# Gated expert FFN written token-major, with the residual added by an identity matmul and the gate applied to weights on GpSimd

## The diff under test

The FFN matmul is turned around: a slice of `u2` is the stationary operand and the expert's weights are the moving one, so the product lands with tokens on the partitions, directly in bank 6; a second matmul into the same place, of a slice of `h` with the identity, adds the residual. GpSimd multiplies the expert's weights by the gate and adds the gated bias to `h`, one unit ahead. ScalarE's `ffn`, VectorE's `h2f` and the four transposes go. The first sequence of a unit is multiplied at the end of the body before, the second where the transposes stood; the next expert's weights are loaded after `h2T` instead of `ffn_y`.

```diff
--- before.py
+++ after.py
@@ -140,7 +140,6 @@
         gate = sb("gate", [P, B])
         gbias = sb("gbias", [P, B])
         wsel = [sb(f"wsel{i}", [P, BU, P]) for i in range(2)]
-        ffn = sb("ffn", [P, W])
 
         wqkav = sb("wqkav", [P, 4, P])
         bv = sb("bv", [P, P])
@@ -157,7 +156,6 @@
         rden = sb("rden", [P, BU, TPB])
 
         h3f = sb("h3f", [P, NT * P])
-        h2f = sb("h2f", [P, W])
         u3t = sb("u3t", [P, NT, P])
         ln = [{n: sb(f"ln{i}_{n}", [P, NT] + w)
                for n, w in (("stats", [6]), ("agg", [2]), ("log", []), ("rstd", []), ("shift", []))}
@@ -204,7 +202,7 @@
             conv_done h0 cen1 sq1 var1 std1 rstd1 u1_ready bu vin_ready scan_done state_ready y1 dterm h1
             cen2 sq2_ready var2 std2_ready rstd2_ready u2_ready msum_ready
             gate_pe gate_dve gate_act pick_ready wsel0 wsel1
-            ffn_y ffn_done h2 h2T h2_ready stats3 agg3 log3 rstd3 u3_normed u3T u3_ready
+            wsel_scaled h2T h2_ready stats3 agg3 log3 rstd3 u3_normed u3T u3_ready
             q_mm k_mm a_mm v_mm q_ready k_ready a_ready v_ready
             qs_ready lv1 lv2 lv4 lv8 lv16 lv32 lv64 lv128 diag_ready grown near_placed far_placed cross_placed
             av den_ready rden_ready h3
@@ -295,7 +293,7 @@
 
             def load_expert(k, par):
                 u = 2 * k + par
-                need(sp, "ffn_y", u - 1)
+                need(sp, "h2T", u - 1)
                 for b in range(BU):
                     e = sp.value_load(pick[0:1, bass.ds(u * BU + b, 1)], min_val=0, max_val=E - 1)
                     sp.dma_start(wsel[par][:, b, :], ins["we"][bass.ds(e, 1), :, :].rearrange("e d o -> (e d) o"))\
@@ -363,9 +361,22 @@
                 pool.memset(t[:, :], 0.0).then_inc(s["pads_ready"], 1)
             pool.wait_ge(s["pads_ready"], PADS)
 
+            def scale_weights(n):
+
+                pool.wait_ge(s[f"wsel{n % 2}"], 32 * (n // 2 + 1))
+                for b in range(BU):
+                    own = seg(h, n)[:, b * L:(b + 1) * L]
+                    at = n * BU + b
+                    pool.tensor_scalar(own, own, gbias[:, at:at + 1], None, ALU.add)
+                    own = wsel[n % 2][:, b, :]
+                    sc = pool.tensor_scalar(own, own, gate[:, at:at + 1], None, ALU.mult)
+                sc.then_inc(s["wsel_scaled"], 1)
+
             def body(u, par):
                 z = u - 4
                 zp = par
+                if live(u + 1):
+                    scale_weights(u + 1)
                 if live(z):
 
                     need(pool, "h3", z + 1)
@@ -395,6 +406,8 @@
 
             pool.wait_ge(s["prefilled"], 16 * FILLS)
             last_slot = pool.to_reg(E * CAP - 1)
+            pool.wait_ge(s["gate_dve"], 4)
+            scale_weights(0)
             units(pool, body, 4)
 
 
@@ -505,12 +518,18 @@
             pe.wait_ge(s["pads_ready"], PADS)
             pe.wait_ge(s["route_bf"], 2)
 
-            def expert_ffn(n):
-                pe.wait_ge(s[f"wsel{n % 2}"], 32 * (n // 2 + 1))
-                for b in range(BU):
-                    mm = pe.matmul(bk[0][:, b * L:(b + 1) * L], wsel[n % 2][:, b, :],
-                                   u2[:, bass.ds(n * W + b * L, L)], start=True, stop=True)
-                mm.then_inc(s["ffn_y"], 1)
+            def expert_ffn(n, b):
+
+                need(pe, "wsel_scaled", n + 1)
+                if b == 0:
+                    need(pe, "u3_ready", n)
+                for t in range(TPB):
+                    rows_, c = (TILE, L - TILE)[t], n * W + b * L + t * TILE
+                    dst = bk[6][0:rows_, b * LP + t * P:b * LP + (t + 1) * P]
+                    pe.matmul(dst, u2[:, c:c + rows_], wsel[n % 2][:, b, :], start=True, stop=False)
+                    mm = pe.matmul(dst, h[:, HEAD + c:HEAD + c + rows_], const("ident"), start=False, stop=True)
+                if b == BU - 1:
+                    mm.then_inc(s["h2T"], 1)
 
             def near_level(n, b, kk, qq):
 
@@ -529,13 +548,6 @@
                         mm = pe.matmul(far_ps[at:at + size, 0, c + size:c + 2 * size], kk[:, c:c + size],
                                        qq[:, c + size:c + 2 * size], start=True, stop=True)
                 return mm
-
-            def turned(dst, src, m):
-
-                b, second = m // TPB, m % TPB
-                n = L - TILE if second else TILE
-                c = b * L + second * TILE
-                return pe.transpose(dst[0:n, m * P:(m + 1) * P], src[:, c:c + n], const("ident"))
 
             def body(u, par):
 
@@ -571,14 +583,10 @@
                     mm.then_inc(s["av"], 1)
                 level(1, 2)
                 if live(u):
-                    need(pe, "h2", u + 1)
-                    need(pe, "u3_ready", u)
-                    for m in range(NT):
-                        mm = turned(bk[6], h2f, m)
-                    mm.then_inc(s["h2T"], 1)
+                    expert_ffn(u, 1)
                 if live(w):
                     need(pe, "u3_ready", w + 1)
-                    need(pe, "ffn_done", min(u + 1, U))
+                    need(pe, "v_ready", w)
                     projection(2, 0, "a_mm")
                 level(2, 4)
                 if live(y):
@@ -650,11 +658,9 @@
                                        qs[vp][:, b * LP + TILE:(b + 1) * LP], start=True, stop=True)
                     mm.then_inc(s["lv128"], 1)
                 if live(u + 1):
-                    need(pe, "ffn_done", u + 1)
-                    need(pe, "v_ready", w + 1)
-                    expert_ffn(u + 1)
-
-            expert_ffn(0)
+                    expert_ffn(u + 1, 0)
+
+            expert_ffn(0, 0)
             units(pe, body, 4)
 
 
@@ -756,15 +762,6 @@
                 act.activation(t["log"][:, :], t["agg"][:, :, 1], ACT.Ln, bias=eps[:, :]).then_inc(s[f"log{stage}"], 1)
                 need(act, f"log{stage}", n + 1)
                 act.activation(t["rstd"][:, :], t["log"][:, :], ACT.Exp, scale=-0.5).then_inc(s[f"rstd{stage}"], 1)
-
-            def expert_ffn(n):
-                need(act, "ffn_y", n + 1)
-                need(act, "h2", n)
-                for b in range(BU):
-                    at = bass.ds(n * BU + b, 1)
-                    f = act.activation(ffn[:, b * L:(b + 1) * L], bk[0][:, b * L:(b + 1) * L], ACT.Identity,
-                                       bias=gbias[:, at], scale=gate[:, at])
-                f.then_inc(s["ffn_done"], 1)
 
             def body(u, par):
                 w, v_, y = u - 1, u - 2, u - 3
@@ -827,8 +824,6 @@
                     need(act, "lv128", v_ + 1)
                     act.copy(attn[:, :, 1, :], far_ps[:, 1, 0:BU * P].rearrange("p (b c) -> p b c", b=BU))\
                        .then_inc(s["cross_placed"], 1)
-                if live(u + 1):
-                    expert_ffn(u + 1)
                 if live(y):
                     need(act, "prob_ready", y + 1)
                     if live(y, 2):
@@ -1128,11 +1122,6 @@
                     need(dve, "ranked", z + 1)
                     need(dve, "slot_ready", z)
                     dve.tensor_reduce(r0["rank"][:, :], r["ranked"][:, :, :], AX_X, ALU.add).then_inc(s["rank_ready"], 1)
-                if live(u):
-
-                    need(dve, "ffn_done", u + 1)
-                    need(dve, "h2T", u)
-                    tt(h2f[:, :], seg(h, u), ffn[:, :], ALU.add).then_inc(s["h2"], 1)
                 if live(y):
                     need(dve, "rden_ready", y + 1)
                     if live(y, 2):
```

## What the kernel has to compute

```python
def _L0_ffn_ref(x, Wg, bg, We, be):
    scores = softmax(mean(x, axis=1) @ Wg + bg)
    idx = argmax(scores, axis=-1)                      # one expert per sequence
    gate = take_along_axis(scores, idx[:, None], axis=-1)
    y = einsum('bsd,bdo->bso', x, We[idx]) + be[idx][:, None, :]
    return gate[:, :, None] * y

h = h + _L0_ffn_ref(_layernorm(h), ...)
h = h + _L1_attn_ref(_layernorm(h), ...)
```

## Where the time went without the edit

| | before |
|---|---|
| median of 3 runs | 639.82 us (639.6 to 641.34) |
| profiled execution: own time / span | 644.57 us / 642.8 us |
| busy, share of span: TensorE / VectorE / ScalarE / GpSimd | 73% / 62% / 47% / 26% |
| chain that ended last, share: TensorE / VectorE / ScalarE / GpSimd | 47% / 17% / 13% / 12% |
| mean granted TensorE clock | 0.866 |
| 420 to 440 us, busy: TensorE / VectorE / ScalarE / GpSimd | 16.02 / 18.67 / 16.66 / 8.64 of 20 us |

### Its profile

The page is one execution under the profiler, slowest core; times in us unless marked ns, Lnnn a source line. Parts: engine busy times, 40 slices in busy tenths (PEclk is TensorE's granted clock), DMA queues, the critical chain, the costliest instruction groups (busy, mean ns, idle before and its releaser), DMA issues.

```text
span 642.8 us, 13827 instructions
## 1 busy us (share of the span) xinstructions
PE 468.4 (73%) x5100; PEld 294.6 (46%) x5100; DVE 396.4 (62%) x1522; ACT 304.0 (47%) x656; POOL 167.1 (26%) x239
## 2 busy tenths in 40 slices
PE   4799999999997436888888888888877666555200
PEld 2344444444442124566666666665655535445200
DVE  4753554554544413699998889999998633744420
ACT  0123323323223136688888778888886562211000
POOL 2000000000000000003333333333333352777773
PEclk9899999999997557899998889999999656955555
DMA  4051121121200000001111111111000017211000
GB/s 157 16 187 42 41 82 42 47 76 42 69 13 0 2 25 10 14 7 42 41 42 35 35 35 35 35 36 34 25 24 23 21 33 230 95 39 34 23 18 1
DMA packets 26435, 29.06 MB, mean 45 GB/s; under 512 B 5255, under 2 KB 20853, under 8 KB 26112
## 3 DMA queue, kind: packets, MB, share of 16 engines
q1 hardware_dynamic: 21584, 23.32, 11.9%
q0 software_dynamic: 4352, 4.47, 2.5%
q10 hardware_dynamic: 432, 0.38, 0.2%
HBM read 15.01 MB, written 17.69 MB: 51 GB/s over the span
## 4 chain that ended last, share of the span: by engine, by line
PE 47%; DVE 17%; ACT 13%; POOL 12%; issue 8%; DMA 2%; SPq 0%; DVEq 0%; POOLq 0%; ACTq 0%
POOL out L404 10%; PE pair L440 9%; PE pair L520 3%; ACT L784 3%; ACT L779 3%; PE pair L529 3%; PE pair L601 3%; PE pair L454 3%; DVE state L991 3%; PE pair L511 2%; PE pair L464 2%; PE pair L557 2%; PE pair L458 2%; PE pair L468 2%; PE pair L480 2%
## 5 line engine op out<-in xcount | busy, mean ns | idle before, releaser
L440 PE MATMUL pair<-xin,wconv 128*128 128x470 f32 x256 | 114.2, 571 | 8.6 <-DMA ssm_out<-in_ssm_out 8.6
L440 PEld LDWEIGHTS pair<-xin,wconv 128*128 128x128 f32 x256 | 49.8, 195 | 63.1 <-issue 54.6
L391 POOL DMA_INDIRECT slots<-pay,slot x64 | 68.9, 1076 | 23.0 <-issue 14.6
L372 POOL TENSOR_SCALAR pay<-cst 128x4 int32<-128x4 f32 x16 | 4.6, 290 | 270.0 <-DVE pay L1143 269.1
L404 POOL DMA_INDIRECT out<-res,u x56 | 54.6, 976 | 28.9 <-issue 16.8
L520 PEld LDWEIGHTS pair<-qs,k 128*32 128x32 f32 x2560 | 30.9, 114 | 59.9 <-DVE near L1085 48.4
L520 PE MATMUL pair<-qs,k 128*32 128x32 f32 x2560 | 40.3, 201 | 23.5 <-DVE near L1085 23.4
L557 PE MATMUL pair<-u,wqkav 128*128 128x470 f32 x96 | 49.5, 601 | 3.2 <-ACT q L790 3.2
L978 DVE TENSOR_TENSOR u<-pair,rstd 128x470 f32<-128x470 f32 x16 | 10.4, 648 | 60.3 <-ACT rstd L728 60.3
L683 PE MATMUL pair<-wexp_c,ut 128*128 128x128 f32 x128 | 24.6, 353 | 26.9 <-DVE res L1236 26.2
L376 POOL TENSOR_SCALAR r_over<-r_rank 128x4 f32<-128x4 f32 x16 | 7.8, 488 | 137.0 <-DVE r_rank L1130 137.0
(11 more groups left out here) (228 smaller groups left out, 1115.3 us busy)
## 6 DMA issues: line engine op xcount, KB each, us to landing
slots<-empty SPq DMA_DIRECT2D x12, 393.0 KB, 3.6
xin<-in_x SPq DMA_DIRECT2D x15, 249.0 KB, 2.9
u<-slots SPq DMA_DIRECT2D x14, 262.0 KB, 4.1
wsel<-in_we SPq DMA_DIRECT2D x32, 64.0 KB, 2.7
out<-plain SPq DMA_DIRECT2D x16, 128.0 KB
out<-plain SPq DMA_DIRECT2D x16, 107.0 KB
wexp<-in_wexp SPq DMA_DIRECT2D x1, 1024.0 KB, 5.0
bexp<-in_bexp SPq DMA_DIRECT2D x1, 1024.0 KB, 7.1
```

What stands on the lines that cost most here:

```text
L391: pool.indirect_dma_start(out=slots, out_offset=bass.IndirectOffsetOnAxis(ap=slot[zp][:, m:m + 1], axis=0), in_=pay[zp][:, m, :], in_offse ...
L440: mm = pe.matmul(psH[par][:, 0:W], wconv[:, j, :], xin[par][:, :, 2 * j:2 * j + L], start=(j == 0), stop=(j == TAPS - 1))
```

## Timing with the edit

Slower: a run takes 1.0% more time than it did.

The changed kernel takes 647.65 us (median of 8 runs, 643.53 to 650.58) against 640.7 us (639.6 to 642.15) before: 1.0105 times as long, 95% interval 1.0077 to 1.0133. The profiled execution took 648.77 us, its span is 647.0 us. The profiled execution of the kernel before (644.57 us, span 642.8 us) lies above the eight timed ones, so the two profiles differ by 4.2 us and the medians by 6.95 us.

What follows compares the result with a forecast made beforehand. No single engine was taken as the limit, but a chain through all, 16.02 us per unit. Gains of 0.23 to 0.39 us over 16 units gave 3.7 to 6.2 us, taken as about 5: 635.0 us, within 628.0 to 641.5.

Steps and rivals of the forecast that it cites:

- the wait for VectorE and the transposes come off the path: Second loop, FFN before the copy of h: removes 0.89 + 0.66 = 1.55 us per unit; four fp32 matmuls cost 1.16 us.
- net gain of 0.23 to 0.39 us per unit: Second loop: copy of h 0.39 us earlier, less at most 0.16 us lost at the end of the body.
- The four matmuls at the end of the body: End of the second loop's body: four matmuls replace two of 235 columns, 1.16 against 1.00 us, at most 0.16 us lost.
- GpSimd's operations fit into its wait of 8.55 us: Second loop: GpSimd's four new operations per unit fit into its 8.55 us wait and come a unit ahead.
- The way to slower that was named: GpSimd's passes stretch VectorE's operations 0.8 us per unit, net 0.5 us lost, about 648 us; slower by over 0.3%: chance 0.14.
- the first unit, where nothing hides GpSimd's work: Second loop's first unit: GpSimd's new operations are unhidden; allowed for, with low clock, by taking about 5 us in all.
- a sum of 3.7 to 6.2 us: Second loop: the gain of 0.23 to 0.39 us per unit over 16 units, before taking about 5 us.
- a low granted clock only makes the matmuls gain less: Matmuls gain less wherever TensorE's granted clock is low; no separate size, covered by taking about 5 us in all.

## Review

### Why the prediction was wrong

The kernel became slower because TensorE ran at half clock in 11 stretches of its second loop instead of 4. Each lasts some 3.4 us and lengthens its unit by about 1.05 us. With five spare matmuls per unit where TensorE waits after the copy of h, none is left, and the changed kernel takes 638.06 us and the kernel before 638.61 us: the loss is gone.

- That the wait for VectorE and the transposes come off the path, and that four matmuls replace them, for a net gain of 0.23 to 0.39 us per unit: the mechanism was right and the size a little low. With GpSimd's scaling left out the undisturbed unit fell from 16.03 to 15.57 us, 0.46 us. From the start of the pairwise-level matmuls just ahead of the transposes to the copy of h it took 2.04 us (402.98 to 405.02), with the four new matmuls in their place 1.57 us (405.19 to 406.76): the copy comes 0.47 us earlier, where 0.39 was forecast. The four matmuls at the end of the body, charged with up to 0.16 us, cost 0.04 us: from their first weight load to that of the next matmul it takes 0.91 us (402.74 to 403.65), with the old two 0.87 us (400.57 to 401.44).
- That GpSimd's operations fit into its wait of 8.55 us and so cost nothing after the first unit: this step failed. They do fit, but VectorE's operations beside them get longer (onehot 0.22 to 0.39 us in one unit), and the unit is 15.79 us with them and 15.57 us without. Half of the gain went there. The way to slower that was named, GpSimd stretching VectorE, was there, but with 0.22 us per unit and not 0.8 us; that the result came near its 648 us is luck.
- That the first unit, where nothing hides GpSimd's work, was covered by taking about 5 us out of a sum of 3.7 to 6.2 us: mis-sized. From gate to first copy of h it takes 9.22 instead of 7.13 us, 2.1 us lost. By these terms alone the kernel would have been some 1.7 us faster (16 x 0.24 less 2.1), not 5.
- That a low granted clock only makes the matmuls gain less: this is the step that turned the sign. The clock was taken as given, and the change altered it: from 0.97 to 0.91 and 0.93 over the steady part of the loop (260 to 360 and 360 to 480 us), 7 half-clock stretches more. These follow the waits of TensorE behind the copy of h, since with the waits filled there were none. GpSimd's work is not what brings them: those operations alone, put into the kernel before, gave 642.92 us and 3 stretches. The unit's length is the likely cause: the changed kernel without any scaling, brought by a spare VectorE operation from 15.57 to 15.81 us per undisturbed unit, had 12 of them and took 649.54 us; without that operation it had 4 and took 637.11 us. The operation also brought a wait of TensorE late in the unit (0.17 us; 0.09 us in the changed kernel, none without the scaling), so the length alone is not shown to be the cause.

Why just this length should be bad was not settled. From the fourth copy of h on, the half-clock stretches of all these kernels began 5.6 to 6.6 us after the copy before them, and those that follow each other come some 17.1 us apart. A unit of 15.8 us that has one is stretched to 16.7 to 17.15 us, nearly that distance, so the next one comes at nearly the same place of the next unit: in the changed kernel a row of six began 5.6, 5.8, 5.9, 6.1, 6.3 and 6.5 us after the copy, and ended there. A unit of 15.57 us (the changed kernel without GpSimd's scaling) is stretched to 16.5 to 16.6 us only, and there they came singly, at 6.5 and 6.6 us. That reads like a beat between the two, but it is an argument: with a shorter spare operation (units of 15.68 us, 638.22 us in all) they were stretched to 16.93 us and had single ones at 5.7 and 5.9 us, and the kernel before, 16.03 and 17.03 us, had three in a row at 6.5 to 6.6 us and then none.

Of the 58 executions of the kernel before that were timed beside the experiments, 9 took 646.65 to 648.54 us, at a mean granted clock of 0.858 to 0.866, where most others show some 0.875. That fits more half-clock stretches in these, but none of the nine was profiled. A shift of the start by 0.6 us changed little in either kernel: 642.19 us before and 646.05 us after the change.

### What to carry to other kernels

A loop whose period is shortened by 1.5% can end slower when TensorE's clock follows from the waits in it: look at the granted clock unit by unit, not at its mean, before a saving of some tenths of a microsecond is believed. Where TensorE waits anyway, a few spare matmuls can cost nothing and be the larger gain; here they left the undisturbed units at 15.79 and 16.03 us and, by the ratios, took 0.7% off the kernel before and 1.6% off the changed one. And work moved to an idle GpSimd is not free when VectorE is on the path beside it: here 4.0 us of it cost 0.22 us per unit.

### What the runs showed of the hardware

TensorE's granted clock fell from 2.4 to 1.2 GHz for some 3.4 us at a time, in a loop in which TensorE is busy for over 80% of the time and its longest single wait between the copy of h and the fall was 0.71 us; and it fell while TensorE was working without a pause, after the waits and not in them (in the changed kernel at some 312.4 to 315.8 us, in which it was busy all the time). With spare matmuls in these waits it did not fall (1.00 in the steady part).

GpSimd and VectorE slowed each other on fp32 operations, though not all of them: GpSimd's pass over h took 0.89 and 0.91 us while VectorE was idle, 1.41 and 1.12 us beside it, and VectorE's r_shifted 285 ns on average beside GpSimd's work, 216 ns without it. The Trainium skill (page "SBUF — State Buffer", section "SBUF: two separate sides") says that the two share a port pair as an exclusive lock, held for a whole instruction, when VectorE's operation is in a two-port mode or has two inputs in SBUF. The trace agrees that both can get longer. But VectorE's product of two SBUF tiles that ran inside GpSimd's 1.41 us kept its 0.42 us, and GpSimd's pass over the weights kept its 0.61 us while a product of 0.41 us ran beside it, so a full block of one engine for an instruction of the other is not seen there.
